# Begin the ten stores of rescaled x1 rows behind the copy of the first chunk's transposed tokens

**Trace summary.** One profiled execution on the slowest core, in us unless ns is written; L12 is line 12 of the kernel. 1 busy time (PEld: TensorE's weight loads), 2 busy tenths in 40 slices (PEclk: granted clock), 3 DMA queues, 4 the chain that ended last, 5 costly groups with the idle time before them and its releaser, 6 DMA issues. The chain is left out here.

```text
span 1850.7 us, 26697 instructions
## 1 busy us (share of the span) xinstructions
PE 1757.8 (95%) x8018; PEld 1433.9 (77%) x8019; DVE 803.7 (43%) x1236; ACT 611.8 (33%) x712; POOL 739.5 (40%) x849
## 2 busy tenths in 40 slices
PE   6999999999999999999999999999499967999996
PEld 5888888888888788887888888888377756888885
DVE  8863421011111344544444355554476766535441
ACT  2311111111111343433444344443243325435431
POOL 0007777776776566555433333333100000223221
PEclk9999999999999999999999999999799976999998
DMA  6323333233222666566666567666745438768753
GB/s 211 108 97 93 93 89 86 59 98 112 91 97 68 188 206 222 187 206 205 204 219 221 203 219 251 223 210 220 278 155 193 162 148 300 232 174 247 216 135 63
DMA packets 126654, 314.13 MB, mean 170 GB/s; under 512 B 22957, under 2 KB 23332, under 8 KB 126556
## 3 DMA queue, kind: packets, MB, share of 16 engines
q1 hardware_dynamic: 79644, 183.04, 28.2%
q0 software_dynamic: 44064, 122.10, 23.7%
q10 hardware_dynamic: 2848, 7.74, 1.1%
HBM read 221.80 MB, written 90.84 MB: 169 GB/s over the span
## 5 line engine op out<-in xcount | busy, mean ns | idle before, releaser
L751 PE MATMUL ps_y<-w_hi,xT_lo 128*128 128x512 f32 x1600 | 628.3, 393 | 8.1 <-DVE w_lo L557 2.5
L753 PE MATMUL ps_y<-w_hi,xT_hi 128*128 128x512 f32 x1600 | 624.5, 390 | 0.0
L752 PE MATMUL ps_y<-w_lo,xT_hi 128*128 128x512 f32 x1600 | 623.6, 390 | 0.0
L697 DVE SCALAR_TENSOR_TENSOR msg<-msg,winv,part_hi 128x1024 f32 x176 | 225.6, 1282 | 355.0 <-ACT part_hi L514 355.0
L496 ACT ACTIVATE y_out<-ps_y 128x512 f32<-128x512 f32 x200 | 119.9, 599 | 780.2 <-PE ps_y L753 770.4
L751 PEld LDWEIGHTS ps_y<-w_hi,xT_lo 128*128 128x128 f32 x1600 | 300.7, 188 | 77.7 <-issue 11.1
L753 PEld LDWEIGHTS ps_y<-w_hi,xT_hi 128*128 128x128 f32 x1600 | 300.6, 188 | 63.8
L752 PEld LDWEIGHTS ps_y<-w_lo,xT_hi 128*128 128x128 f32 x1600 | 300.8, 188 | 62.3
L419 POOL DMA_INDIRECT msg<-y_scratch,row_idx x176 | 183.4, 1042 | 337.1 <-PE ps_u L796 289.7
L557 DVE TENSOR_TENSOR w_lo<-w_stage,w_hi 128x1024 fp32r<-128x1024 f32 x80 | 94.6, 1220 | 325.8 <-ACT w_hi L490 325.8
L514 ACT ACTIVATE part_hi<-msg,winv 128x1024 fp32r x176 | 193.4, 1145 | 111.2 <-PE ps_u L796 69.8
(11 more groups left out here) (263 smaller groups left out, 1980.8 us busy)
## 6 DMA issues: line engine op xcount, KB each, us to landing
y_scratch<-y_out SPq DMA_DIRECT2D x190, 256.0 KB, 2.1
w_stage<-w_all SPq DMA_DIRECT2D x80, 512.0 KB, 5.5
e_stage<-w SPq DMA_DIRECT2D x64, 512.0 KB, 5.5
u_scratch<-u_sb SPq DMA_DIRECT2D x20, 512.0 KB, 3.0
u_sb<-u_scratch SPq DMA_DIRECT2D x10, 512.0 KB, 3.8
u_rows<-u_scratch SPq DMA_DIRECT2D x10, 512.0 KB, 4.8
y_root<-y_scratch SPq DMA_DIRECT2D x10, 512.0 KB, 5.7
y_gate<-y_scratch SPq DMA_DIRECT2D x10, 512.0 KB, 4.7
```

The source lines that it names most:

```text
L697: nc.vector.scalar_tensor_tensor(m, m.bitcast(F32), winv[:, ds(g, 1)], part_hi[:, j, :].bitcast(F32), ALU.mult, ALU.subtract)
L751: nc.tensor.matmul(ps_y[:, (half * T + t) % 4, :], lo, w_hi[half][:, k, :], start=(k == 0), stop=False)
L752: nc.tensor.matmul(ps_y[:, (half * T + t) % 4, :], hi, w_lo[half][:, k, :], start=False, stop=False)
L753: i = nc.tensor.matmul(ps_y[:, (half * T + t) % 4, :], hi, w_hi[half][:, k, :], start=False, stop=(k == KT - 1))
```

**Old kernel.**

| what | before |
|---|---|
| time, median of 3 runs | 1854.63 us (1851.44 to 1856.03) |
| profiled execution, its own time | 1852.45 us |
| its span in the profile | 1850.7 us |
| TensorE (PE) matmuls busy | 1757.8 us, 95% |
| VectorE (DVE) busy | 803.7 us, 43% |
| ScalarE (ACT) busy | 611.8 us, 33% |
| GpSimd (POOL) busy | 739.5 us, 40% |
| mean granted TensorE clock | 0.972 of full speed |

**Task.**

```python
xn = layernorm(x1)                              # 1250 x 1024
logits = xn @ router_w + router_b               # 8 experts and a ninth, "null"
top_v, top_i = top_k(softmax(logits), 2)
gates = sum(one_hot(top_i, 9) * top_v[..., None], axis=-2)
h = gelu(einsum('btd,edf->ebtf', xn, w1))       # w1: 8 x 1024 x 512
y = einsum('ebtf,efd->ebtd', h, w2)             # w2: 8 x 512 x 1024
out = x1 + einsum('bte,ebtd->btd', gates[..., :8], y) + gates[..., 8:] * xn
```

**Change tried.** The rescale of each tile stays where it was. The wait for the rescale and the store of the tile become a function of their own, and ScalarE calls it for the ten tiles behind the copy of the first chunk's transposed tokens.

```diff
                         act.wait_ge(z_bl[t], 16)
                         nc.scalar.activation(base_of(t), base_of(t), ACT.Identity, scale=null[:, 0, t:t + 1], bias=null[:, 1, t:t + 1]).then_inc(z_base, 1)
+
+                    def store_base(t):
+
                         act.wait_ge(z_base, t + 1)
                         rest = min(P, N - t * P)
                         act.dma_start(out[t * P:t * P + rest, :], base_of(t)[0:rest, :]).then_inc(z_bst, 16)
@@
                     for t in range(T):
                         keep_base(t)
                     turn_hi(1)
+                    for t in range(T):
+                        store_base(t)
                     for q in range(4, 8):
                         split_hi(0, 0, q)
                     gelu(0)
```

**Estimate beforehand.** The prediction took the third phase's start to be bound by the first gather's latency, not TensorE; -4.4 + 1.1 + 1.0 = -2.3 us gave 1852.3 us, range 1848.8 to 1856.5.

**After the run.** The edit hardly moved the run time (+0.29%).

| what | before | after |
|---|---|---|
| median | 1854.63 us (1851.44 to 1856.66, 11 runs) | 1859.77 us (1857.11 to 1862.58, 11 runs) |
| after / before | | 1.0029, 95% interval 1.002 to 1.0039 |
| span of the profiled execution | 1850.7 us | 1857.8 us |
| PE / DVE / ACT / POOL busy | 1757.8 / 803.7 / 611.8 / 739.5 us | 1762.2 / 804.3 / 611.1 / 738.6 us |
| mean granted TensorE clock | 0.972 | 0.970 |

The kernel became slower by about 5 us. The two profiled spans differ by 7.1 us, but 2.5 us of that lie ahead of the changed code: the first product that sums the one-hot entries (`ps_rt`) starts at 1532.75 us before and at 1535.27 us after.

The account below looks back on a forecast made before the run.

Parts of the forecast that it names:

- what bounds the beginning of the third phase: Third phase's products wait for the first chunk's gather, slowed by ten stores; moving them lands it 4.4 us earlier.
- the second gather: Beside the ten late stores it takes 9.5 us, landing at 1562.9 us, wanted at 1561.8 us: a 1.1 us wait.
- ScalarE issues ten stores (10 x 0.34 = 3.4 us): Behind the first chunk's copy, ScalarE issues all ten stores ahead of the four w2 splits, taking 3.4 us.
- stay about where they were: w2 splits that began at 1557.55 us, next weights and wait for all stores hardly move; 1.0 us charged.
- the strongest other way: 5 MB of stores delay second gather, weights and store wait by 8 to 10 us: about 1859 us; slower by over 0.3%: 0.07.

**Why the prediction was wrong.**

The kernel became slower by 0.29% (1859.77 against 1854.63 us); forecast was a small gain, to 1852.3 us, with a range of 1848.8 to 1856.5 us.

**The main cause of the outcome is that ScalarE was held by its own ten store issues.** The forecast took the price of an issue, 0.34 us, from stores that stood 1.66 us apart, each behind a rescale. Ten in a row cost a median of 1.21 us each.

**Right: what bounds the beginning of the third phase.** I said that the first gather takes 9.54 us because it runs beside the ten stores, and would take about 5.1 us without them. It took 5.42 us, and the first chunk's transposes came 4.40 us earlier. With the stores left early but cut to an eighth of their bytes, the gather was down to 6.27 us as well.

**Wrong, but harmless: the second gather.** I charged 1.1 us for it, as if it would take 9.5 us beside the late stores. It took 6.4 us, and TensorE did not wait for it.

**Wrong, and the step that failed: "ScalarE issues ten stores (10 x 0.34 = 3.4 us)", so that the w2 splits "stay about where they were".** The splits of expert 0's w2, and behind them the GELU of the first chunk, were held by 10.6 us and not by 3.4 us. Before, there were 5.9 us of slack: the GELU waited 3.7 us for TensorE, and its result lay ready 2.2 us before TensorE took it up. TensorE had gained 4.18 us by the second chunk's transposes. It then lost 4.61 us waiting for the GELU, 0.83 us waiting for the next chunk's tokens, and 1.81 us because the next product ran partly at half clock, behind the wait (granted clock 0.74 of full speed where it had been 1.00). With smaller pieces that makes 8.12 us, which leaves it 3.94 us behind. I had charged 1.0 us for all this. With 8.1 us in its place and nothing for the second gather, the sum is -4.4 + 8.1 = +3.7 us, the measured sign; the measured medians differ by 5.1 us.

**What shows it.** With the same ten late stores cut to an eighth of their bytes (an issue 0.44 us) the kernel took 0.9974 of the time before. When ScalarE was then kept busy with idle work, so that the w2 splits began as late as in the changed kernel, the ratio was 1.0019, and TensorE's waits were nearly those of the changed kernel, 4.48 and 0.83 us. The difference between those two ratios, 0.45%, is about 8 us for the hold with no more bytes; the full change stands at 1.0029.

**What the strongest other way said, and what of it holds.** I had put the danger in the bytes: second gather, weights and the wait for the stores held back, to about 1859 us. The size was right by luck: in the changed kernel another mechanism made it, after the first gather TensorE waited there for none. But the bytes are not free. With the same full stores spread among ScalarE's other work, the GELU was on time and the ratio still 1.0014, since the third gather came 2.74 us late and ScalarE waited 3.55 us for weights of the next expert. So spreading them wins back only about half of the loss, and loosely so: the intervals, 1.0001 to 1.0027 and 1.002 to 1.0039, overlap. Hold and bytes do not add up. From the start of the one-hot sums to the fourth chunk's transposes the kernel before took 54.78 us; the late stores took 51.53 us with neither price (narrow), 58.47 us with the hold alone (narrow, ScalarE kept busy), 56.39 us with the bytes and without the late GELU (full, spread), and 58.78 us with both (the change). Either price eats the gain. With the stores issued by SyncE the ratio was 1.0048: SyncE was held 1.19 us an issue instead and sent the next weights late, and the third gather came 2.67 us late.

**Open:** what holds an issue back. That the cost goes with the bytes of stores in a row is shown. The bytes still to be moved do not decide it: in the kernel before, 2.0 MB were outstanding when the ninth store was issued in 0.34 us (eight stores issued, 2.22 MB moved on that queue by 1551.5 us), and in the changed kernel only 1.25 MB when the fifth took 1.24 us (four stores issued, 0.85 MB moved by 1557.7 us). So the theory that each issue waits until bytes of the earlier ones are moved is not borne out. The spacing of the issues differed, 1.66 us against none; through what it acts, no run shows.

**What to carry to other kernels.**

An issue time read from stores that stand apart is not the price of the same stores in a row: here a run of ten large stores held the engine that issued them for 10.6 us instead of 3.4 us. So place such a run where that engine has as much slack, or let the stores stand apart: 1.66 us apart, stores of 512 KB cost 0.34 us each, and about 1.2 us apart they still cost 1.17 to 1.85 us. Moving transfers off one latency moves their bytes onto another; look at what is waited for in the next 15 us, gathers and weights included, before the gain is counted. A hold on an engine off the path makes no wait until its slack is used up (5.2 us against a slack of 5.9 us made none here), and then TensorE pays for the wait and again for the lower clock behind it.

**What the runs showed of the hardware that was not expected.**

The time of a store's issue in a row followed its bytes: 512 KB cost a median of 1.21 us on ScalarE and 1.19 us on SyncE, 64 KB on ScalarE 0.44 us, and 512 KB spaced 1.66 us apart 0.34 us. 512 KB in 1.21 us would be 433 GB/s, but that was not the pace of the data. While the changed kernel issued its stores (1555 to 1566 us), ScalarE's queue moved 3.38 MB and all queues together 355 GB/s; 1.6 MB of the 5.12 MB were still to be moved when ScalarE went on at 1566.2 us. The Trainium skill gives, in "DMA: Bandwidth & Descriptors", Specifications, a fabric ceiling of 435 GB/s; the measured 355 GB/s lie below it and do not test it. The same page says in Issuing engines are not separate DMA queues that issuing from several engines saves only the time to initiate a DMA, "which is usually small relative to the DMA itself"; in this case the ten issues took 10.6 us, and the bytes of all ten were moved about 17 us after the first issue (1554.75 to about 1572 us). That is not small, and the measurement decides.

Loads did not behave so. In the kernel before, SyncE issued the eight 512 KB loads of the tile `base` in a row (ns, min/median/max), though they took up to 13.3 us to land:

```profile
L1312 SPq DMA_DIRECT2D base<-x_scratch x8: 432/432/479, 1516.2 to 1519.6; - x8
...
DMA to landing us min/median/max: 7.1/9.9/13.3
```

An issue took 432 ns, and none of the eight had landed when the last was issued (the first began at 1516.2 us and the quickest took 7.1 us): some 4 MB, an estimate from eight times 512 KB. Why loads are taken at once and stores are held back, no run here shows.
